# First attention in 112 contraction rows with one product per pair, and another order of the loads

**Profile.** How to read it: one execution, slowest core, us unless ns; L and a number is a source line. 1 busy time by engine, 2 the same in 40 slices (tenths; PEclk the granted TensorE clock), 3 DMA queues, 4 the chain that set the end, 5 groups by cost and what they waited for, 6 DMA issues and landing times.

```text
span 165.6 us, 4426 instructions; the slowest of 8 cores (161.6 to 165.6 us)
## 1 busy us (share of the span) xinstructions
PE 150.1 (91%) x1658; PEld 108.9 (66%) x1658; DVE 117.2 (71%) x275; ACT 112.8 (68%) x219; POOL 98.8 (60%) x168
## 2 busy tenths in 40 slices
PE   0589999499999999999999999989899999999983
PEld 0324575125884666765777676757588999999972
DVE  4394969667937589989896587995888676853521
ACT  3414397994689976777768689987637999573810
POOL 8639947897940445875580705576953568459350
PEclk9999999955589999999999999999999999999999
DMA  3799998868400590000019700000000000000000
GB/s 96 242 286 353 346 317 303 252 196 240 175 4 4 153 265 29 0 4 0 0 54 318 325 9 4 4 0 0 6 0 4 0 4 2 4 34 4 32 32 32
DMA packets 6580, 17.11 MB, mean 103 GB/s; under 512 B 1952, under 2 KB 3360, under 8 KB 5920
## 3 DMA queue, kind: packets, MB, share of 16 engines
q1 hardware_dynamic: 6560, 16.84, 31.8%
HBM read 16.29 MB, written 0.52 MB: 102 GB/s over the span
## 4 chain that ended last, share of the span: by engine, by line
PE 73%; DMA 10%; DVE 7%; ACT 4%; issue 3%; SPq 1%; POOL 1%; DVEq 0%; ACTq 0%
PE bank L1369 9%; PE bank L1412 9%; DMA arena<-in_w2T 8%; PE bank L1310 6%; PE bank L1004 4%; PE bank L1138 4%; PE bank L1086 4%; PE bank L1040 3%; PE bank L1067 3%; PE bank L986 3%; DMA kT<-in_kT 3%; PE bank L1069 3%; PE bank L1014 2%; PE bank L1294 2%; PE bank L1139 2%
## 5 line engine op out<-in xcount | busy, mean ns | idle before, releaser
L636 POOL TENSOR_TENSOR arena<-arena 128x512 f16<-128x512 f32 x8 | 10.2, 1275 | 14.7 <-ACT arena L837 14.7
L215 POOL TENSOR_TENSOR arena<-arena,half 128x1 f32<-128x1 f32 x16 | 8.9, 558 | 13.6 <-DVE arena L204 13.6
L230 ACT ACTIVATE arena<-xs,arena 128x256 f32<-128x256 f32 x16 | 9.6, 600 | 10.1 <-POOL arena L217 9.8
L1369 PE MATMUL bank<-arena,w1T 128*128 128x128 f16 x264 | 16.1, 219 | 0.0
L1412 PE MATMUL bank<-w2T,arena 128*128 128x256 f16 x132 | 15.5, 272 | 0.0
L1369 PEld LDWEIGHTS bank<-arena,w1T 128*128 128x128 f16 x264 | 15.4, 98 | 0.1
L620 POOL TENSOR_TENSOR arena<-arena 128x512 f16<-128x512 f32 (+1 forms) x12 | 12.0, 1014 | 5.8 <-ACT arena L903 3.2
L1412 PEld LDWEIGHTS bank<-w2T,arena 128*128 128x128 f16 x132 | 12.7, 98 | 1.4
L891 ACT ACTIVATE arena<-bank,late 128x128 f32<-128x128 f32 x44 | 12.5, 380 | 1.0 <-PE bank L1369 1.0
L1558 DVE TENSOR_REDUCE arena<-bank 128x8 f32<-128x512 f32 x16 | 10.6, 685 | 3.4 <-PE bank L1040 3.3
L1196 PE MATMUL bank<-arena,wA 128*128 128x128 f16 x192 | 12.4, 220 | 0.4 <-DVE arena L1685 0.4
(11 more groups left out here) (208 smaller groups left out, 412.8 us busy)
## 6 DMA issues: line engine op xcount, KB each, us to landing
arena<-in_w SPq DMA_DIRECT2D x3, 1024.0 KB, 13.4
arena<-in_Wq SPq DMA_DIRECT2D x4, 512.0 KB, 4.9
arena<-in_Wo SPq DMA_DIRECT2D x4, 512.0 KB, 6.3
arena<-in_Cq SPq DMA_DIRECT2D x4, 384.0 KB, 3.7
arena<-in_w1T SPq DMA_DIRECT2D x1, 1408.0 KB, 9.7
arena<-in_w2T SPq DMA_DIRECT2D x1, 1408.0 KB, 12.5
halves<-in_halves SPq DMA_DIRECT2D x1, 992.0 KB, 19.2
arena<-in_Dq SPq DMA_DIRECT2D x4, 192.0 KB, 3.3
```

Source lines behind the costliest of these rows:

```text
L636: g.tensor_tensor(PT3[:, p, 1, b], PTf[:, b], PT3[:, p, 0, b], ALU.subtract).then_inc(l_pl, 1)
L1369: last = pe.matmul(bank[HID4[(p + c) % 2]][:, (j - j0) * P:(j - j0 + 1) * P], w1T[:, wp, k, j * P:(j + 1) * P], xT4[:, p, xp, k, :], start ...
```

**Timings so far.**

| | before |
|---|---|
| time, median of 3 runs | 168.32 us |
| profiled execution | 167.4 us |
| its span, slowest core (core 3) | 165.6 us |
| spans of the 8 cores | 161.6 to 165.6 us |
| mean granted TensorE clock of the cores | 0.959 to 0.989 |
| busy: PE, DVE, ACT, POOL | 150.1, 117.2, 112.8, 98.8 us |

**Task.**

```python
# first attention: 32 query heads of 8 elements share 8 key heads, 64 queries and 64 keys in a sequence
qh = q.reshape(B, S, KV, G, D).transpose(0, 2, 3, 1, 4)
kh = k.reshape(B, S, KV, D).transpose(0, 2, 1, 3)
scores = jnp.einsum('bkgsd,bktd->bkgst', qh, kh) / scale
weights = jax.nn.softmax(scores, axis=-1)
...
# first feed-forward: weights rounded to -1, 0, 1
gamma_w = jnp.clip(jnp.mean(jnp.abs(w)), 1e-05, None)
w_dq = jnp.clip(jnp.round(w / gamma_w), -1.0, 1.0) * gamma_w
...
x = x + jnp.tanh(g_xattn[0]) * _L0_xattn_ref(_layernorm(x, axis=-1), ctx_512, ctx_512)
x = x + jnp.tanh(g_ffn[0]) * _L0_ffn_ref(_layernorm(x, axis=-1), ...)
```

**Modification.** Queries are now split into halves in token layout, before they are transposed. For each of two key-head halves `h`, 96 rows hold query high, low, high (32 rows each) against key high, high, low, and 16 more rows hold the maxima, so that one matmul of 112 rows gives what two gave. `a_pass1` uses the same tiles, in two matmuls of half the width. Loads come in another order: the three feed-forward weights before the weights of the second attention. Their rounding takes one VectorE pass instead of two, and ScalarE's `Sign` does the clipping. `u_product` of the first group waits for the sums over those weights. All engines' orders change. In the second attention the sums of both sequences go into one set of 64 columns, which halves the reciprocals.

```diff
-EARLY = dict(g=4, ident=P, kvmask=4, rowhalf=2, lomask=16)
+EARLY = dict(g=4, ident=P, id16=P // 2, keymask=8, rowhalf=2)
...
+        def tile_keys(engine, t):
+            return engine.tensor_tensor(kM[:, t % 2].rearrange("p b h k n -> p (b h) k n"),
+                                        keys[:, bass.ts(t, 2)].rearrange("p b h n -> p (b h) n").unsqueeze(2).broadcast_to([P, 4, 4, SEQ]),
+                                        keymask.unsqueeze(3).broadcast_to([P, 4, 4, SEQ]), ALU.mult)
...
-            sp.dma_start(kT[:, :, :], d["kT"]).then_inc(ld_kT, 16)
+            for n in range(2):
+                sp.dma_start(keysf[0:96, bass.ts(n, 4)], d["keys"][:, bass.ts(n, 4)]).then_inc(ld_keys[n], 16)
             sp.dma_start(xs[:, 1:, :], d["x"][:, 1:]).then_inc(ld_x, 16)
             sp.dma_start(ctx2[:, :, :], d["ctx"]).then_inc(ld_ctx, 16)
+            sp.dma_start(wraw[:, 0], d["w0"][0]).then_inc(ld_w0[0], 16)
+            sp.dma_start(wraw[:, 1], d["w0"][1]).then_inc(ld_w0[1], 16)
+            sp.dma_start(wraw[:, 2], d["w0"][2]).then_inc(ld_w0[2], 16)
             head_weights(0)
+            sp.dma_start(late[:, :], d["late"]).then_inc(ld_late, 16)
+            head_weights(1)
             sp.dma_start(tables[:, :], d["tables"]).then_inc(ld_tables, 16)
+            sp.dma_start(kT[:, :, :], d["kT"]).then_inc(ld_kT, 16)
             sp.dma_start(kTs[:, :, :], d["kTs"]).then_inc(ld_kTs, 16)
-            for k in range(3):
-                sp.dma_start(wraw[:, k], d["w0"][k]).then_inc(ld_w0, 16)
-            sp.dma_start(late[:, :], d["late"]).then_inc(ld_late, 16)
             sp.dma_start(halves[:, :], d["halves"]).then_inc(ld_halves, 16)
-            head_weights(1)
             head_weights(2)
...
-            def a_keys(t, p):                      # POOL
-                ...
-                g.tensor_tensor(kB[:, p], src.unsqueeze(2).broadcast_to([P, 2, 8, SEQ]), ...)
+            def a_qnlow(n, p):                     # POOL, tiles 1 to 3
+                ...
+                g.tensor_tensor(qN[:, t % 2, :, 1, :], q_natural(t), qN[:, t % 2, :, 0, :], ALU.subtract).then_inc(a_ql, 1)
...
             def absolute_sum(k, p):                # ACT
-                a.wait_ge(ld_w0, 48)
+                a.wait_ge(ld_w0[k], 16)
...
-            for g in range(4):                     # PE, a_trans: float32
-                last = pe.transpose(bank[0][0:64, g * P:(g + 1) * P], q[:, g], idf)
+            for h in range(2):                     # float16
+                for g in range(4):
+                    last = pe.transpose(dst[:, (4 * h + g) * P:(4 * h + g + 1) * P], qN[:, p, 2 * g + h].rearrange("n s c -> n (s c)"), id16)
...
-                    pe.matmul(bank[MAX1[j % 2 if t < 2 else 0]][:, :], qA[0:64, p, b, 2 * gp:2 * gp + 2, :].rearrange("p g n -> p (g n)"),
-                              kA[0:64, p, b].rearrange("p k n -> p (k n)"), start=True, stop=True).then_inc(a_p1, 1)
+                    for h in range(2):             # a_pass1
+                        last = pe.matmul(bank[MAX1[j % 2 if t < 2 else 0]][:, h * 4 * SEQ:(h + 1) * 4 * SEQ],
+                                         qM[:, p, b, h, 2 * gp:2 * gp + 2, :].rearrange("p g n -> p (g n)"),
+                                         kM[:, p, b, h].rearrange("p k n -> p (k n)"), start=True, stop=True)
+                    last.then_inc(a_p1, 1)
...
                     for c in range(2):             # a_scores
-                        pair = 2 * (j % 2) + c
-                        dst = bank[4 + j % 2][:, c * D:(c + 1) * D]
-                        pe.matmul(dst, kA[:, p, b, 2 * pair:2 * pair + 2, :].rearrange("p k n -> p (k n)"),
-                                  qA[:, p, b].rearrange("p g n -> p (g n)"), start=True, stop=False)
-                        last = pe.matmul(dst, kB[0:80, p, b, 2 * pair:2 * pair + 2, :].rearrange("p k n -> p (k n)"),
-                                         qB[0:80, p, b].rearrange("p g n -> p (g n)"), start=False, stop=True)
+                        last = pe.matmul(bank[4 + j % 2][:, c * D:(c + 1) * D], kM[:, p, b, j % 2, 2 * c:2 * c + 2, :].rearrange("p k n -> p (k n)"),
+                                         qM[:, p, b, j % 2].rearrange("p g n -> p (g n)"), start=True, stop=True)
...
-                (warm_up, (1,)),                   # 12 matmuls
-                (keep_warm, (2, 6, 9, 10, 11, 12, 13, 15, 16, 17, 20, 22)),
+                (keep_warm, (0, 1, 2, 3, 4, 5, 7, 8, 9, 12, 13, 16, 17, 18, 19, 22, 23, 24, 25, 26, 33, 44, 45, 49)),
...
-                (u_product, (24, 61, 77, 92)),
+                (u_product, (52, 70, 93, 107)),
...
-            def ternary_clip(k, p):                # DVE
-                v.tensor_scalar(wraw[:, k], wraw[:, k], rgam[:, k:k + 1], 1.0, ALU.mult, ALU.min).then_inc(q_r1, 1)
             def ternary_round(k, p):
-                v.tensor_scalar(wraw[:, k], wraw[:, k], -1.0, BIG, ALU.max, ALU.add).then_inc(q_r2, 1)
+                v.tensor_scalar(wraw[:, k], wraw[:, k], rgam[:, k:k + 1], BIG, ALU.mult, ALU.add).then_inc(q_r1, 1)
...
-            def a_qcopy(t, p):                     # DVE
-                v.tensor_copy(qB[0:64, p], qA[0:64, p]).then_inc(a_qb, 1)
+            def a_qhigh(t, p):
+                v.tensor_copy(qN[:, p, :, 0:3:2, :], q_natural(t).unsqueeze(2).broadcast_to([P, 8, 2, 32])).then_inc(a_qh, 1)
-            def a_qlow(t, p):                      # 64x512 from the bank
-                v.tensor_tensor(qA[64:128, p].rearrange("p b g n -> p g b n"), ...)
...
+            def a_qevac_late(n, p):                # tiles 2 and 3; ScalarE does 0 and 1
+                v.tensor_copy(dst, src).then_inc(a_qf, 1)
```

More of the change, by code:

```diff
@@ L94, in build @@
         kTs = sb("kTs", [P, BATCH, SEQ])
-        khT = sb("khT", [P, BATCH, SEQ], F16)
-        klT = sb("klT", [P, BATCH, SEQ], F16)
+        keys = sb("keys", [P, BATCH, 2, SEQ], F16)
         early_at, n_early = offsets(EARLY)
@@ L123, in build @@
         half = sb("half", [P, 1])
+        big = sb("big", [P, 1])
         ones_sum = sb("ones_sum", [P, P])
@@ L224, in f @@
                     a.wait_ge(read, t - 1)
+                if ln is ln1 and t >= 2:
+                    a.wait_ge(a_ql0 if t == 2 else a_ql, 1)
                 a.wait_ge(ln.shift, ln.base + t + 1)
@@ L250, in build @@
         ln1 = Norm(0, m1, S_Q)
[L251 to L254, removed]
+        qN = m1.take([2, 8, 4, 32], F16)
+        qM = m1.take([2, 2, 2, 4, SEQ], F16)
+        kM = m1.take([2, 2, 2, 4, SEQ], F16)
         mx1 = m1.take([2, 2, 16])
@@ L283, in build @@
         PT3 = m3.take([2, 2, 2, 512], F16)
-        rs3 = m3.take([2, P])
-        rh3 = m3.take([2, P], F16)
-        rr3 = m3.take([2, P], F16)
+        rs3 = m3.take([2, SEQ])
+        rh3 = m3.take([2, SEQ], F16)
+        rr3 = m3.take([2, SEQ], F16)
         rb3 = m3.take([2, 512])
@@ L663, in _ @@
[L663 to L668, removed]
+                (zero_blocks, (0, 1, 18, 46)),
+                (bias_zero, (2,)),
+                (rstd(g, ln1), (3, 4, 5, 10)),
+                (zero_corners, (6, 9)),
+                (a_qnlow, (7, 11, 15)),
+                (zero_values, (8,)),
@@ new lines, in _ @@
+                (a_values, (12, 14, 17, 21)),
+                (a_keys_late, (13, 16)),
+                (bias_scale, (19,)),
+                (bias_parts, (20, 22, 23)),
+                (rstd(g, ln2), (24, 26, 35, 36)),
+                (l_keys, (27, 25, 31)),
+                (f_rparts, (28, 29, 38, 39)),
+                (f_xbias, (30, 33, 44, 48)),
+                (l_values, (34, 32, 42)),
+                (f_round, (37, 40, 43, 49)),
+                (rstd(g, ln3), (41, 45, 50, 51)),
+                (b2_scale, (47,)),
@@ new lines, in _ @@
+                (l_plow(0), (52, 58, 63, 67)),
+                (l_plow(1), (53, 59, 64, 68)),
+                (b2_parts, (54, 56, 57)),
+                (router_weights, (55,)),
+                (l_clow(0), (60, 62, 69, 72)),
+                (l_clow(1), (61, 65, 70, 73)),
+                (rstd(g, ln4), (66, 71, 75, 77)),
+                (e_comb, (74, 76, 81, 85)),
+                (e_low(0), (78, 82, 86, 89)),
+                (e_low(1), (79, 83, 87, 90)),
+                (e_low(2), (80, 84, 88, 91)))
@@ new lines, in _ @@
+                (a_exps(2), (13, 24, 35, 45)),
+                (a_exps(3), (14, 25, 36, 46)),
+                (a_oevac, (19, 29, 42, 48)),
+                (u_out, (21, 33, 50, 63)),
+                (ternary_out, (22, 28, 47)),
+                (v_out, (23, 34, 53, 67)),
+                (wa_high, (27, 37, 55, 71)),
+                (wb_high, (30, 44, 58, 77)),
+                (normalise(a, ln2, f_tr), (39, 40, 59, 60)),
+                (f_xevac, (49, 57, 65, 66)),
+                (l_keys_high, (51, 52)),
@@ new lines, in _ @@
+                (f_silu(0), (54, 61, 68, 73)),
+                (f_silu(1), (56, 62, 69, 74)),
+                (f_hevac, (64, 70, 78, 81)),
```

(123 more changed lines are left out.)

435 lines of the change are left out of this document (141 added, 294 removed).

**Effect.** Change in run time: -3.1%.

The changed kernel takes 162.82 us (median of 4 runs) where the kernel before takes 168.26 us: a ratio of 0.969, with a 95% interval of 0.963 to 0.976. One run of the changed kernel, at 178.95 us with one die at a clock of 0.825, is left out of the ratio. The profiled execution took 162.51 us with a span of 160.7 us on its slowest core (core 0); the spans of the cores are 158.0 to 160.7 us and their clocks 0.978 to 1.000.

What follows compares the result with a forecast made beforehand. The prediction took TensorE to bound the kernel from about 12 us to the end: 168.3 - 4.6 (score matmuls) - 1 (relief) + 1.5 (unread matmuls) = 164.2 us, less 0.4 (clock), 163.8 us, between 159.5 and 167.8.

Steps and rivals of the forecast that it cites:

- TensorE bounds the stage, so work that leaves its queue counts nearly in full, and that of other engines little: From about 12 us to the end: TensorE busy 150.1 of 165.6 us, stopping only 3.4 us for maxima in the first attention.
- 32 score matmuls less are worth 4.6 us: Exact scores: 32 of 64 matmuls removed, 21 at 0.11 us and 11 at 0.21 us, the lower clock; 4.6 us saved.
- A shorter stretch at the lower clock gives 0.4 us: Stretch near 30 to 40 us: fewer waits save part of up to 7 us lost to the clock; 0.4 us taken off.
- VectorE and GpSimd get relief, which shortens the waits for maxima by about 1 us: First attention: less VectorE and GpSimd work, low keys alone 7.7 us of GpSimd, may shorten TensorE's waits by about 1 us.
- The unread matmuls that stand in for the head-weight products cost 1.5 us: Head-weight products move behind the first three tiles' start; useless matmuls filling the gap are charged about 1.5 us.
- The strongest way to the other side, about 171.5 us, by the order of loads: First 35 us: TensorE waits on VectorE, ScalarE and feed-forward weights, 3 us more idle, some 5 us more lower clock; slower 0.11.
- The sum: Whole kernel: 168.3 - 4.6 - 1 + 1.5 = 164.2 us, less 0.4 us for the clock, predicted as 163.8 us.

**Why the time fell, and where the prediction was right and wrong.**

**Main cause.** The kernel fell from 168.26 to 162.82 us because the first feed-forward product starts earlier, at 51.6 to 54.1 us over the cores instead of 55.3 to 59.3 us; from that product to the end of the slowest core it is 106.3 us before and 106.6 us after. In the changed kernel this early start rests on the feed-forward weights that arrive early and on their rounding in one VectorE pass instead of two. With the first head group's weights loaded ahead of them again, and nothing else in the queue held up, the changed kernel took 168.24 us, all of the gain back. With the two rounding passes put back alone, it took 165.82 us, 3.0 us of it back. With each of its score matmuls issued twice, it took 161.79 us, nothing back.

Seen from the kernel before, the same 5.4 us look otherwise. Unread matmuls that fill its waits for VectorE's maxima, and so hold the clock up, brought it to 165.30 us; with the second score matmul left out as well it took 163.58 us, with the old loads and two rounding passes. So the lower clock and TensorE's work were what the old order lost most by (4.7 us together), and early weights and a single pass are what the new order needs in order not to lose it on ScalarE and VectorE. The parts are not to be added up, since a late part costs more in an order that is laid out for an early one, and lowers the clock too (0.949 to 0.979 with the weights late). How the 5.4 us divide among load order, rounding, clock and removed matmuls stays open: early loads or a single rounding pass in the old order were not tried, nor the new order with its clock held up.

**TensorE bounds the stage, so work that leaves its queue counts nearly in full, and that of other engines little.** This is the step that failed. With each of the 32 new score matmuls issued twice, the changed kernel took 161.79 us, no slower. The prediction read it from a chain of waits on TensorE from 12 us to the end and from 150.1 busy us of 165.6. The chain of the kernel before does run nearly all on TensorE up to 81 us, but not to the end: from 84.2 to 96.8 us it is the load of the second feed-forward's weights. This misreading cost nothing, as the whole gain lies ahead of it. In the new order ScalarE and VectorE pace much of that stage: the chain that ended last goes through ScalarE's sums of the feed-forward weights, TensorE's idle time in the span rose from 15.5 to 18.1 us, and VectorE's passes cost 3.0 us when put back.

**32 score matmuls less are worth 4.6 us.** Near in size for the old order, and zero in the new. With the second score matmul left out of the kernel before, the time fell by 3.8 us to 164.46 us. Some 1 to 2 us of this were the lower clock's doing: with the clock held up, the same edit brought 1.7 us by the times (165.30 to 163.58 us) and 2.4 us by the ratios to the kernel before (3.5 us by the ratio with the clock let fall). The prediction had part of that in its price of 0.21 us for a score matmul at the lower clock.

**A shorter stretch at the lower clock gives 0.4 us.** The mechanism was right, the term was far too small. On the slowest core the granted clock was at the lower of its two levels (1.2 GHz) for 13.6 us, from about 33.3 us on, and is so for 3.4 us on the slowest core now. It fell behind 30 to 33.3 us, where TensorE waited three times, 0.79 to 0.87 us each, for VectorE's maxima. With 20 unread matmuls put there the kernel before took 165.30 us, 3.0 us less, with a mean clock of 0.990 to 1.000 on all cores instead of 0.959 to 0.989. By the Trainium skill, "TensorE: Matmul & The Clock Gate", Part 1, activity is what releases the throttle. The run agrees in that the clock did not fall with the waits filled; but in the kernel before, the slowest core stayed at the lower level through 12 us in which TensorE never stopped (34 to 46 us).

**VectorE and GpSimd get relief, which shortens the waits for maxima by about 1 us.** The relief counted, but not only there. TensorE's wait for the maxima in the first pass fell from 3.4 to 1.6 us on the slowest core; and VectorE's second rounding pass alone, which the prediction did not price, was worth 3.0 us in the new order.

**The unread matmuls that stand in for the head-weight products cost 1.5 us.** No run bears it out. A single one of them lies on the chain that ended last (0.43 us at 21.0 us), and twice the score matmuls, 32 more at some 0.11 us each, cost nothing in the same stage.

**The strongest way to the other side, about 171.5 us, by the order of loads.** It did not come true, though it named the right dependence, that on the 3 MB of feed-forward weights: in the changed order they arrive in time, and the sums over them come at 28.7 us on the slowest core instead of 37.9 us. The same order with those weights behind 1.25 MB of others gave 168.24 us, and 176.53 us where the queue of loads also waited for GpSimd.

**The sum.** It gave 163.8 us and the chip 162.82 us. That they are so near is luck, as errors cancel: 4.6 us for work that is worth nothing in the new order, 1.5 us charged that no run bears out, and too little or nothing for the clock, the loads and VectorE's passes.

**What to carry to other kernels.**

A chain of waits without a gap on one engine shows what binds at the clock and in the order of that run. Before counting removed work in full, double what is left of it: if the time stays, that work no longer binds in the new kernel, though it may have in the old one, as here. Look for a milestone behind which little changes (here the first feed-forward product, 106.1 to 107.3 us from the end in all kernels but one, which had 108.0 us), and ask of each experiment first when it comes. Take parts away from the new kernel and add them to the old one: here the two ways gave different lists of what the gain is made of. In a schedule of fixed orders, the position of a load and what its queue waits for are part of the critical path: the first feed-forward weight issued 4.6 us later, behind 1.25 MB of other loads, cost 5.4 us.

**What the runs showed of the hardware.**

Useless work made the kernel faster: 20 matmuls of 256 columns placed behind four matmuls of the first pass, between which TensorE had waited three times for 0.79 to 0.87 us, kept the clock at or near its upper level and saved 3.0 us. The clock's fall is not the same on all cores of one execution: in the kernel before, with the same instructions, mean clocks of 0.959 to 0.989 gave spans of 161.6 to 165.6 us. The three waits are the same on all eight cores to 0.01 us, and the lower level behind them lasted 3.5 us on cores 0, 5 and 6 and 13.6 us on core 3.

VectorE and GpSimd can hold each other up, and in each of two runs it was one of them that lost. Two VectorE passes over 128 by 2048 float32 values took 2.55 us beside GpSimd operations on single columns, and 6.06 us beside GpSimd operations with two inputs of 512 to 1024 elements; GpSimd's own took 1.27 and 1.89 us there, as they did elsewhere in that run without such passes (1.90 us). The other way round, GpSimd's two operations on a 16 by 1 tile took 4.61 us together while VectorE ran four such passes in a row, which took 1.2 to 1.3 us each, and 0.56 us in the changed kernel. The Trainium skill, "GPSIMD Engine Reference", section 1 (Specifications), says that GpSimd shares its SBUF interfaces with VectorE and that they contend when VectorE runs in a mode with two ports or has two SBUF inputs. The traces agree in that each lost time to the other in one of the two runs, with the numbers above; which of VectorE's modes these passes ran in, no row shows.
